# Graph network with extrema over neighbours: two accumulators per graph in turn, their join, and a new order of work

### What is the reference?

```python
# layer 0 (h_mod = x_i W_a + x_j W_b + b, for each edge)
mean = s1 / deg_safe
std  = sqrt(relu(s2 / deg_safe - mean * mean) + EPS)
mx   = max over neighbours of h_mod
mn   = min over neighbours of h_mod
m    = concat([mean, mx, mn, std])
out  = concat([x, m, m * log_deg / AVG, m * AVG / log_deg]) @ W_post + b_post
x    = layernorm(x + out)
# layer 1
m    = relu(relu(h @ W1 + b1) @ W2 + b2)
msg  = relu(A @ m)
r, z = sigmoid(...), sigmoid(...)
n    = tanh(i_n + r * h_n)
x    = layernorm(x + (1 - z) * n + z * h)
```

### What was edited?

Each graph has two accumulators, `ext[b][0]` and `ext[b][1]`. ScalarE copies slots 0 and 1 into them; the other 11 slots are folded by VectorE into the two in turn, so that a fold waits for the fold before the last one. A new maximum of 1024 columns joins both in `ext_w`; the two smaller maxima follow as before. The products that add biases are put first, as one matmul for both halves, ahead of the wait for the data; the message takes its three bf16 parts in the outer loop, each remainder waited for by itself. In the last pair both roots move from GpSimd to ScalarE (Sqrt, its table asked for ahead) and VectorE (reciprocal). The order of all engines is a new one: every entry of the tables of steps differs.

```diff
-    return s - (s + SLOTS - 1) // SLOTS
+    return s // SLOTS * FOLDS + max(s % SLOTS - 2, 0)      # FOLDS = SLOTS - 2
...
-LATE = ("AMP", ..., "YO", "OUT")
+LATE = ("AMP", ..., "YO", "OUT", "ROOTH", "ROOTO")
...
-        ext = [sb(f"ext{i}", [P, GT * N]) for i in range(2)]
+        ext = [[sb(f"ext{i}{k}", [P, GT * N]) for k in range(2)] for i in range(2)]
+        ext_w = sb("ext_w", [P, GT * N])
...
             def m2_product(q, c, past):
-                pe.wait_ge(emptied, through(later(past, pool_step(q, "M1"))))
+                empty(past)
+                o = pool_ps[:, c:c + H * P].rearrange("p (h n) -> p h n", h=H)
+                pe.matmul(o, ones_p[:], b_parts[:, 4 * D:6 * D].unsqueeze(1).to_broadcast([P, H, 2 * D]),
+                          start=True, stop=False)
+                pe.wait_ge(emptied, through(pool_step(q, "M1")))
                 for nh in range(H):
-                    o = pool_ps[:, c + nh * P:c + (nh + 1) * P]
-                    pe.matmul(o, m1_t[:, nh * P:(nh + 1) * P], w2_s[:], start=True, stop=False)
-                    i = pe.matmul(o, ones_p[:], b_parts[:, 4 * D:6 * D], start=False, stop=True)
+                    i = pe.matmul(o[:, nh, :], m1_t[:, nh * P:(nh + 1) * P], w2_s[:], start=False, stop=(nh == H - 1))
...
             def message(q, c, past):
-                pe.wait_ge(m2_rest, q(2, 2))
-                for half in range(H):
-                    for n, part in enumerate(parts):
+                for n, part in enumerate(parts):
+                    if n:
+                        pe.wait_ge(m2_rest, q(2, n))
+                    for half in range(H):
...
             def gates(q, c, past, t0):
-                pe.wait_ge(emptied, through(later(past, pool_step(q, "MSG"))))
+                empty(past)
+                o = pool_ps[:, c:c + 2 * 4 * D].rearrange("p (b n) -> p b n", b=2)
+                pe.matmul(o, ones_p[:], b_parts[:, 0:4 * D].unsqueeze(1).to_broadcast([P, 2, 4 * D]),
+                          start=True, stop=False)
+                pe.wait_ge(emptied, through(pool_step(q, "MSG")))
...
-            def first_slot(q, b):
+            def first_slot(q, b, i):
                 if some(n := q(2, b - 1)):
-                    act.wait_ge(halved, n)
-                s = stream(q, b, 0)
+                    act.wait_ge(joined, n)
+                s = stream(q, b, i)
                 c = main_slot(s)
                 act.wait_ge(selected, burst_of(s) + 1)
-                copy(ext[b][:], main_ps[:, c:c + 2 * BANK]).then_inc(taken, 1)
+                copy(ext[b][i][:], main_ps[:, c:c + 2 * BANK]).then_inc(taken, 1)
...
             def h_squares(q):
+                if q.j == NPAIR - 1:
+                    act.activation(blank[:, 1:2], blank[:, 0:1], ACT.Sqrt)
                 act.wait_ge(y_h_s, q(1, 1))
                 act.activation(squares_h[:], y_h[:], ACT.Square, scale=D ** -0.5).then_inc(squares_h_s, 1)
+                if q.j == NPAIR - 1:
+                    act.wait_ge(var_h_s, q(1, 1))
+                    act.activation(stats_h[:, 1, :], stats_h[:, 0, :], ACT.Sqrt, bias=eps_col[:]).then_inc(root_h_s, 1)
... (the same in o_squares with stats_o)
             def fold(q, b, i):
-                s = stream(q, b, i)
+                s = stream(q, b, i + 2)
                 c = main_slot(s)
-                if i == 1:
-                    dve.wait_ge(taken, q(2, b + 1))
-                elif some(n := q(2 * (SLOTS - 1), b * (SLOTS - 1) + i - 1)):
-                    dve.wait_ge(folded, n)
+                into = ext[b][i % 2]
+                if i < 2:
+                    dve.wait_ge(taken, q(4, 2 * b + i + 1))
+                else:
+                    dve.wait_ge(folded, q(2 * FOLDS, b * FOLDS + i - 1))
                 dve.wait_ge(selected, burst_of(s) + 1)
-                dve.tensor_tensor(ext[b][:], main_ps[:, c:c + 2 * BANK], ext[b][:], ALU.max).then_inc(folded, 1)
+                dve.tensor_tensor(into[:], main_ps[:, c:c + 2 * BANK], into[:], ALU.max).then_inc(folded, 1)
...
             def extrema(q, b, i):
                 if i == 0:
+                    dve.wait_ge(folded, q(2 * FOLDS, (b + 1) * FOLDS))
+                    dve.tensor_tensor(ext_w[:], ext[b][0][:], ext[b][1][:], ALU.max).then_inc(joined, 1)
+                elif i == 1:
+                    dve.wait_ge(joined, q(2, b + 1))
+                    dve.tensor_tensor(ext_h[:], ext_w[:, 0:2 * N], ext_w[:, 2 * N:4 * N], ALU.max).then_inc(halved, 1)
...
+            def last_root(q, root_s, root, inverse):
+                dve.wait_ge(root_s, q(2, 1))
+                dve.reciprocal(inverse, root).then_inc(root_s, 1)
```

More of the change, by code:

```diff
@@ L70 @@
 POOL_STEPS = {
[18 rows of a table removed]
[17 rows of a table added]
 }
 SELECT_STEPS = {
[L91 to L95, removed]
@@ L96 @@
-    ("SELECT", 0, 10): (-480.42, -483.20, -469.48), ("SELECT", 0, 11): (-476.73, -478.67, -466.13),
-    ("SELECT", 0, 12): (-473.79, -473.74, -429.07),
+    ("SELECT", 0, 0): (-528.10, -608.86, -522.97), ("SELECT", 0, 1): (-523.65, -574.80, -519.28),
+    ("SELECT", 0, 2): (-522.02, -565.99, -514.70), ("SELECT", 0, 3): (-520.21, -547.23, -509.22),
+    ("SELECT", 0, 4): (-518.42, -542.76, -505.47), ("SELECT", 0, 5): (-515.31, -538.42, -496.85),
+    ("SELECT", 0, 6): (-511.31, -526.19, -492.04), ("SELECT", 0, 7): (-510.14, -518.48, -484.91),
@@ L98 @@
+    ("SELECT", 0, 8): (-507.98, -516.20, -483.32), ("SELECT", 0, 9): (-503.04, -507.51, -481.26),
+    ("SELECT", 0, 10): (-496.10, -504.06, -474.34), ("SELECT", 0, 11): (-492.63, -493.86, -471.83),
+    ("SELECT", 0, 12): (-489.79, -489.73, -463.69),
 }
 ACT_STEPS = {
-    ("FIRST", 0, 0): (-511.79, -545.22, -506.01), ("STD", 0, 0): (-503.48, -532.38, -516.62),
-    ("STD", 1, 0): (-494.81, -485.64, -471.97), ("FIRST", 1, 0): (-493.97, -499.88, -480.52),
-    ("LOG", 0, 0): (-484.04, -487.90, -470.08), ("SQH", 0, 0): (-460.39, -459.41, -390.60),
@@ L103 @@
-    ("NEW", 0, 0): (-419.07, -425.73, -255.61), ("SQO", 0, 0): (-347.25, -368.12, -86.01),
+    ("FIRST", 0, 0): (-528.11, -605.65, -522.45), ("FIRST", 0, 1): (-527.72, -582.20, -520.95),
+    ("STD", 0, 0): (-522.37, -543.62, -532.22), ("STD", 1, 0): (-514.91, -516.59, -462.32),
+    ("FIRST", 1, 0): (-510.58, -523.97, -493.10), ("FIRST", 1, 1): (-510.17, -522.45, -485.59),
+    ("LOG", 0, 0): (-502.80, -501.41, -475.02), ("SQH", 0, 0): (-476.12, -471.13, -418.91),
+    ("NEW", 0, 0): (-430.90, -430.79, -145.21), ("SQO", 0, 0): (-368.89, -386.29, -129.80),
@@ L104 @@
 }
 VECTOR_STEPS = {
[L106 to L126, removed]
+    ("CENTRE_W", 0, 0): (-577.69, -530.26, -305.67), ("TABLE", 0, 1): (-558.99, -741.20, -557.70),
+    ("TABLE", 0, 2): (-551.91, -694.52, -554.17), ("TABLE", 0, 3): (-549.36, -660.40, -547.63),
@@ new lines @@
+    ("TABLE", 0, 4): (-543.41, -611.72, -543.98), ("TABLE", 1, 1): (-533.50, -609.79, -531.49),
+    ("FOLD", 0, 0): (-528.26, -582.93, -521.67), ("TABLE", 1, 2): (-527.61, -587.03, -531.08),
+    ("TABLE", 1, 3): (-527.53, -585.66, -530.41), ("FOLD", 0, 1): (-527.39, -573.56, -520.78),
+    ("FOLD", 0, 2): (-526.57, -573.07, -517.73), ("TABLE", 1, 4): (-526.30, -576.69, -529.03),
+    ("FOLD", 0, 3): (-524.46, -567.91, -515.66), ("FOLD", 0, 4): (-523.58, -566.00, -514.84),
+    ("FOLD", 0, 5): (-522.85, -560.38, -513.70), ("FOLD", 0, 6): (-522.22, -554.33, -506.49),
@@ new lines @@
+    ("FOLD", 0, 7): (-521.87, -544.91, -506.35), ("FOLD", 0, 8): (-521.14, -543.19, -504.50),
+    ("FOLD", 0, 9): (-520.66, -534.66, -504.01), ("FOLD", 0, 10): (-516.89, -532.81, -501.59),
+    ("EXT", 0, 0): (-516.73, -515.26, -500.75), ("FOLD", 1, 0): (-513.22, -527.19, -500.08),
+    ("FOLD", 1, 1): (-511.63, -525.56, -489.76), ("EXT", 0, 1): (-509.75, -507.84, -491.34),
+    ("EXT", 0, 2): (-508.03, -507.80, -487.71), ("FOLD", 1, 2): (-503.29, -520.66, -489.31),
+    ("FOLD", 1, 3): (-503.18, -509.53, -488.42), ("FOLD", 1, 4): (-502.42, -505.38, -487.92),
@@ new lines @@
+    ("FOLD", 1, 5): (-501.58, -504.89, -487.89), ("FOLD", 1, 6): (-499.39, -503.12, -486.09),
+    ("FOLD", 1, 7): (-497.76, -503.12, -484.19), ("FOLD", 1, 8): (-497.37, -502.32, -480.04),
+    ("FOLD", 1, 9): (-496.96, -501.46, -479.55), ("FOLD", 1, 10): (-496.39, -501.43, -474.61),
+    ("EXT", 1, 0): (-496.02, -499.94, -471.94), ("EXT", 1, 1): (-493.36, -490.32, -464.44),
+    ("EXT", 1, 2): (-491.50, -487.56, -462.28), ("VARH", 0, 0): (-480.03, -475.74, -424.01),
+    ("CENTRE", 0, 0): (-402.49, -422.60, -300.35), ("CENTRE", 0, 1): (-384.43, -392.88, -291.32),
@@ L127 @@
+    ("VARO", 0, 0): (-371.54, -385.36, -240.79), ("JOIN", 0, 0): (-362.64, -587.08, -429.34),
 }
 GPSIMD_STEPS = {
[L129 to L132, removed]
@@ L133 @@
-    ("AMP", 0, 0): (-466.06, -467.39, -440.70), ("ATT", 0, 0): (-465.78, -464.27, -428.87),
[4 rows of a table removed]
-    ("MINUS", 0, 0): (-412.99, -418.72, -341.82), ("PLUS", 0, 0): (-410.02, -424.62, -292.61),
```

(49 more changed lines are left out.)

### Where does the old version spend its time?

The page is one execution under the profiler, slowest core; times in us unless marked ns, Lnnn a source line. Parts: engine busy times, 40 slices in busy tenths (PEclk is TensorE's granted clock), DMA queues, the critical chain, the costliest instruction groups (busy, mean ns, idle before and its releaser), DMA issues.

```text
span 650.5 us, 16435 instructions
## 1 busy us (share of the span) xinstructions
PE 598.6 (92%) x5733; PEld 410.2 (63%) x5733; DVE 588.4 (90%) x696; ACT 478.4 (74%) x979; POOL 376.8 (58%) x671
## 2 busy tenths in 40 slices
PE   7888999999999999999999999999999999998892
PEld 4565667666666666676666666666666666675541
DVE  4899999999999999999999999999999999999943
ACT  3666676778787878878787877878787786885721
POOL 3714547555565765657575565758566565757351
PEclk7999999999999999999999999999999999999997
DMA  3200101000010101001010100101010100000000
GB/s 101 75 22 3 37 6 38 6 22 22 3 38 13 39 6 30 21 3 46 5 47 5 30 22 17 30 6 47 5 30 7 36 18 6 15 2 10 1 17 17
DMA packets 22844, 14.64 MB, mean 23 GB/s; under 512 B 12266, under 2 KB 22636, under 8 KB 22764
## 3 DMA queue, kind: packets, MB, share of 16 engines
q1 hardware_dynamic: 22602, 13.56, 7.5%
q10 hardware_dynamic: 162, 0.03, 0.0%
HBM read 11.49 MB, written 2.10 MB: 21 GB/s over the span
## 4 chain that ended last, share of the span: by engine, by line
PE 70%; ACT 11%; issue 8%; DVE 8%; DMA 1%; POOL 0%; SPq 0%; POOLq 0%; ACTq 0%; DVEq 0%
PE main_ps L669 28%; DVE ext L1059 7%; PE pool_ps L660 7%; PE pool_ps L648 6%; PE pool_ps L770 5%; PE pool_ps L619 4%; PE pool_ps L707 3%; PE pool_ps L709 3%; PE pool_ps L708 3%; ACT onehot L894 2%; ACT L965 2%; PE pool_ps L753 1%; PE pool_ps L638 1%; PE pool_ps L636 1%; PE pool_ps L728 1%
## 5 line engine op out<-in xcount | busy, mean ns | idle before, releaser
L1059 DVE TENSOR_TENSOR ext<-main_ps,ext 128x1024 f32<-128x1024 f32 x384 | 469.5, 1223 | 33.9 <-PE main_ps L669 16.1
L669 PE MATMUL main_ps<-onehot,tab_t 32*128 32x256 f32 x3328 | 243.8, 403 | 13.7 <-DVE ext L1059 5.7
L669 PEld LDWEIGHTS main_ps<-onehot,tab_t 32*128 32x128 f32 x3328 | 149.7, 184 | 74.0 <-DVE ext L1059 47.8
L894 ACT ACTIVATE onehot<-pool_ps,mbias 128x512 f32<-128x512 f32 (+1 forms) x224 | 145.7, 654 | 35.5 <-PE pool_ps L660 34.1
L660 PE MATMUL pool_ps<-adjt_all,match 128*128 128x256 bf16 x448 | 87.8, 278 | 11.3 <-ACT u_p L910 5.8
L845 ACT ACTIVATE tab_t<-pool_ps 128x512 f32<-128x512 f32 (+1 forms) x128 | 65.8, 514 | 28.5 <-PE pool_ps L648 27.4
L648 PE MATMUL pool_ps<-ident,table 128*128 128x128 f32 x416 | 71.1, 285 | 7.7 <-ACT ms_t L845 5.1
L1071 DVE TENSOR_TENSOR table<-table,c_val 128x104 f32<-128x104 f32 (+3 forms) x128 | 71.7, 561 | 5.2 <-ACT c_val L845 4.9
L660 PEld LDWEIGHTS pool_ps<-adjt_all,match 128*128 128x128 bf16 x448 | 32.9, 97 | 60.3 <-ACT onehot L894 25.5
L648 PEld LDWEIGHTS pool_ps<-ident,table 128*128 128x128 f32 x416 | 46.5, 141 | 29.4 <-ACT onehot L894 15.4
L492 POOL TENSOR_TENSOR r_h<-n_parts,rz 128x256 f32<-128x256 f32 x15 | 11.2, 748 | 72.6 <-ACT n_parts L944 72.6
(11 more groups left out here) (153 smaller groups left out, 957.6 us busy)
## 6 DMA issues: line engine op xcount, KB each, us to landing
adj_f<-in_adj_tr SPq DMA_DIRECT2D x32, 256.0 KB, 2.8
x_t<-in_x_tr SPq DMA_DIRECT2D x32, 64.0 KB, 2.5
out<-y_out SPq DMA_DIRECT2D x32, 64.0 KB, 1.9
match<-in_match SPq DMA_DIRECT2D x1, 448.0 KB, 3.6
w_ext<-in_w_post SPq DMA_DIRECT2D x2, 48.0 KB
w_ms<-in_w_post SPq DMA_DIRECT2D x2, 48.0 KB
ident<-in_ident SPq DMA_DIRECT2D x1, 64.0 KB, 3.3
w_s<-in_w SPq DMA_DIRECT2D x4, 16.0 KB, 2.0
```

The lines of the kernel that those rows point to most:

```text
L669: return pe.matmul(main_ps[:, at:at + N], tab_t[b][rows, i * P:(i + 1) * P], onehot[i // 2][rows, t * N:(t + 1) * N], start=True, stop=True)
L894: act.activation(onehot[d][:, 0:n], pool_ps[:, c:c + n], ACT.Relu, bias=mbias[:]).then_inc(emptied, 1)
L1059: dve.tensor_tensor(ext[b][:], main_ps[:, c:c + 2 * BANK], ext[b][:], ALU.max).then_inc(folded, 1)
```

### How long did it take before?

| | before |
|---|---|
| median of 3 runs | 651.09 us (651.06 to 651.24) |
| the profiled execution | 652.27 us, span 650.5 us |
| PE (matmuls) busy | 598.6 us, 92% |
| DVE (VectorE) busy | 588.4 us, 90% |
| ACT (ScalarE) busy | 478.4 us, 74% |
| POOL (GpSimd) busy | 376.8 us, 58% |
| folds on DVE | 384 of 1223 ns |
| ScalarE's first copies | 32 of 1018 ns |
| SELECT on PE | 3328 matmuls, 243.8 us busy |

### Faster or slower?

New time over old: 1.0166, so slower.

The changed kernel takes 662.35 us (median of 4, 661.49 to 662.88) against 651.16 us for the kernel before on the same chip: ratio 1.0166, 95% interval 1.0151 to 1.0182. The forecast was 640 us, in a range of 630 to 653.

A forecast was written before the change was run, and what follows sets the result against it. The prediction took PE and DVE to bound the steady stretch, with PE binding once folds were relieved. From 651.1 us it took 10 for the pairs and 2 for the end, 639, and said 640 us, range 630 to 653.

The forecast's parts named there:

- PE and DVE both bound the kernel: Steady stretch: PE and DVE, busy 95.9 and 95.3 us of 100, were both taken to limit the kernel.
- a shorter chain of folds gives 10 us: Steady stretch: two accumulators loosen the folds' dependence, and PE regains 0.7 us in each of 15 pairs, 10 us.
- the relief that I priced: VectorE's folds, per pair: some 14 adjacent neighbours each save up to 0.15 us, making 2 us.
- PE then binds, and half of its idle 1.5 us per pair comes back: Steady stretch: with folds relieved PE limits; half its 1.5 us idle per pair returns, 0.7 us x 15 = 10 us.
- The dependence between folds costs up to 0.15 us: VectorE's folds: each adjacent pair can save up to 0.15 us, from 1.28 us in a row against 1.13 when independent.
- The join costs a fold's time, 1.22 us: VectorE, each graph's accumulators: the new SBUF maximum of 1024 columns should take about 1.22 us.
- the rival's 656 us: ScalarE's two further copies precede one-hots and gate outputs, the order fits less well: 0.4 us more per pair; slower 0.19.
- The end: Last pair: roots -1.5 and about -1, biases and message another 0.5 to 1 off, last join +1.2; net -2 us.
- the last join at +1.2: End of the kernel: the last maximum joining two accumulators costs 1.2 us back.

### Why was the prediction wrong?

**The main cause of the slowdown is the new order of work, a term that the prediction's sum did not have.** With one accumulator per graph and all the small parts, the old order took 650.1 us and the new order 667.2 us, run beside each other: 17 us, with no second accumulator in either. The changed kernel has both, the new order and two accumulators, and took 662.35 us (1.0166 of the kernel before, where the new order with one accumulator took 1.0221). In the middle of the kernel a pair of graphs takes 38.3 us in place of 37.6. The time from SELECT burst 9 to burst 10, of the 13 of a pair, went from 4.42 to 5.33 us, in both kernels with the new order: PE has five product steps there where it had four, and was busy 5.04 us in place of 3.98. The other gaps gave back too little. The pair before the last takes 2.7 us more (with one accumulator, 38.5 us in the old order and 41.6 in the new).

Of the 8.4 us lost over 12 middle pairs 5.5 are idle time of PE. Little of it is VectorE: with every fold halved, the changed kernel's pair was 38.1 us and the old order's 37.4, as far apart as before, and the waits of PE that the profile puts down to VectorE rose by 2.1 us only, from 0.5 to 2.6. Part is ScalarE: with 4.4 us in front of the burst that refills the slot of its second copy, the waits for it rose from 11.9 to 15.0 us, and with ScalarE's functions replaced by one that needs no table load the two orders were 37.8 and 37.4 us a pair. Which step's place costs the other 0.4 us isn't settled. Moving three steps back shortened the gap from burst 9 to 10 to 4.6 us and lengthened two others by more (ratio 1.0226 in place of 1.0166).

**"PE and DVE both bound the kernel", and a shorter chain of folds gives 10 us: wrong.** This is the step that failed in the sum. DVE was busy 95.3 us of 100, and I read that as a bound. With one accumulator and the old order, cutting each fold to half its columns took DVE to 65 us of 100 and the pair from 37.6 to 37.4 us only (the kernel by 1.1%, 7 us, more than half of it before the third pair). That was over five times the relief that I priced, 2 us of DVE per pair, from which I had expected 0.7 us per pair. The trace of the kernel before says as much: from 92 to 543 us the profile puts 0.5 us of PE's waits down to VectorE and 11.9 us to ScalarE. DVE was busy because folds were there to be done between bursts that came at PE's pace; had they been done sooner, it would have waited, and it did: in the changed kernel folds waited 44.1 us for PE in place of 16.1.

**"PE then binds, and half of its idle 1.5 us per pair comes back": wrong.** Of PE's waits that the profile names in 451 us of the kernel before, 11.9 of 12.4 us stood in front of banks that ScalarE had yet to empty, in a fixed order of steps. A faster VectorE isn't in that chain.

**The dependence between folds costs up to 0.15 us: nearly right, from a row that was misread.** Two folds in a row took 2.35 us in place of 2.48 and began 1.13 us apart in place of 1.26, so it is 0.13 us. The 1.28 us that I took for dependent folds was five folds' time divided by five, and it held two waits for PE's next burst: there VectorE was following PE. In the middle of the old order there was next to nothing to win. In the new order there was something: with one accumulator PE waited 15.8 us for folds from 92 to 543 us, with two 2.6 us, and the kernel with two was some 3.6 us faster.

**The join costs a fold's time, 1.22 us: too low on average.** It took 1.22 us at best and 1.38 us on average. Where it met GpSimd, in the first graph of most pairs, it took 1.58 us, and GpSimd's subtraction beside it 1.71 us in place of 0.72.

**Two more copies on ScalarE, the rival's 656 us: the right sign with another mechanism behind most of it.** The rival named both the copies and the order, and gave 0.4 us a pair. With the old order kept, the copies and the join cost 57.6 us (707.7 against 650.1 us): a burst waited 1.49 us for the slot that ScalarE had to empty, and in the stretch from 200 to 500 us PE's mean granted clock was 0.97, where the kernel before had 1.00. With the new order they cost nothing on balance: with two accumulators it took 1.0166 of the kernel before, with one 1.0221. So the two parts of the change have no prices of their own. The new order makes room for the second copy, and with it still costs more than the two accumulators bring. The forecast gave the order no price at all.

**The end: right in sign, a little too large.** I had summed roots, biases and message at -3 us and the last join at +1.2, net -2. The small parts alone gave the ratio 0.9965 (0.9953 to 0.9977), 2.3 us, and took 2.0 us off the stretch behind the last burst. The first root went from 2.58 to 0.77 us between the variance and h. In the changed kernel the stretch behind the last burst, which holds the join, fell from 35.0 to 33.7 us, by 1.3.

### What carries over to other kernels?

A busy share of 95% doesn't make an engine a bound: before pricing its relief, ask which wait of the other engines ends on it (here 0.5 us of 12.4), or halve its work in a trial and see what the whole gives back (here 0.2 us of a pair of 37.6). A time per instruction that is read from a row of several holds the waits between them; take the starts. When several in-order engines hand few buffers round, a new order of their lists is a change by itself, to be priced gap by gap: list which steps stand between two events of the pacing engine, before and after, and look for the gap that got one more. When another engine's copy is to free a shared buffer, look at what stands ahead of it in that engine's list: in the old order, where four copies stood ahead of it, PE waited 1.49 us, and 32 such copies of 1.02 us with as many joins cost the kernel 57.6 us, part of it through PE's lower clock.

### What did the runs show of the hardware?

Independent VectorE operations overlap at their edges: a fold of 1.22 us let the next begin 1.13 us after its own start, and one that depended on it and waited for nothing else 1.25 to 1.26 us.

A maximum with both inputs in SBUF and a GpSimd operation slow each other: in the changed kernel the join of 1.22 us took 1.58 us and GpSimd's subtraction of 0.72 us took 1.71 us where they met. The folds, with one input in PSUM, kept 1.22 us (1.23 at most) beside GpSimd. The Trainium skill, page "SBUF — State Buffer", section "Who interferes with whom", states that a VectorE instruction with two SBUF inputs contends with a GpSimd instruction that reads SBUF, and that one with at most one SBUF input, outside the 2-port performance modes, doesn't. These numbers agree with it.

PE's clock can drop in the middle of a kernel in which PE is otherwise busy over 90% of the time. In the changed kernel with M1 moved ahead of burst 9, PE was busy 0.62 us of the 2 us from 360 to 362 us and idle for the other 1.38; the granted clock was 0.50 (1.2 GHz) in the next windows and 1.00 again from 366 us on, and the burst in between took 2.09 us for 1.15. A wait of 1.49 us in the kernel with two accumulators and the old order, at 366 us, left the clock at 1.00 in the windows around it, though that kernel's mean from 200 to 500 us was 0.97. No run here tells the two apart.
